# More edge columns fetched by SyncE and ScalarE, byte offsets for their rows, and deeper buffers in a four-layer graph network

## The chip, the cores and the metric

The kernel runs on one core of a Trainium2 chip. Its time is the device time of one execution in microseconds (us), the median of several. Engine names as in the profile: PE is TensorE, DVE is VectorE, ACT is ScalarE, POOL is GpSimd, SP is SyncE. "SPq" and "ACTq" in a row are the instruction streams of SP and ACT where they start DMAs.

## The reference

Four graph layers on 12500 nodes of 64 features, with a layer norm after each. There are 212500 edges, sorted by destination. Every layer gathers a row for each edge by its source and sums over the edges of a destination:

```python
x = _layernorm(x + _L0_gnn_ref(x, src, dst), axis=-1)   # sum of x[src] / sqrt(deg_out*deg_in)
x = _layernorm(x + _L1_gnn_ref(x, edge_index, edge_attr_16, ...), axis=-1)   # attention, 4 heads
x = _layernorm(x + _L2_gnn_ref(x, edge_index, ...), axis=-1)                 # plain sum of x[src]
x = _layernorm(x + _L3_gnn_ref(x, node_vec1, src, dst, edge_weight1, edge_attr_64, ...), axis=-1)  # transformer
```

The last layer also needs a small network of three 64x64 matrix products on the 64 features of each edge (`silu`, `silu`, linear). It depends on no node, so the kernel computes it beside layer three.

## The kernel before

The edges are padded and laid out as 128 partitions by 1664 columns (`COLS`), cut into 26 chunks of 64 columns (`CHUNKS`, `STEP`). Each layer is a stage. Stage 1 is `first_phase` (it also counts degrees, by matmuls on one-hot matrices), stage 2 `attention_phase`, stage 3 `sum_phase` with the edge network in `network_extra`, stage 4 `transformer_phase`. Between them stand a short carry phase, which passes partial sums from one partition to the next (`carry_row`, L784), and node phases (L876, L886).

Within a stage the source rows of one column (128 rows of 256 or 288 bytes) are fetched by one indirect DMA of POOL: L298 in stages 1 and 3, L655 in stages 2 and 4. One or two columns of a chunk are fetched without POOL. Column 63 is fetched by SP and column 62 by ACT, row by row: `near_column` loads 32 row numbers from SBUF into registers (TENSOR_LOAD, L272) and then starts 32 DMAs with a register address (L275), four times for a column. In the instruction stream such a DMA is preceded by two register instructions, FUSED_REGOPS (the row number times the row's size) and MOVE. How many columns they take:

| stage | SP | ACT | POOL | buffers |
|---|---|---|---|---|
| 1 | chunks 5 to 24 | chunks 10 to 24 | 1629 | 6 |
| 2 | chunks 0 to 25 | chunks 0 to 25 | 1612 | 2 |
| 3 | chunks 0 to 24 | chunks 9 to 24, after the whole network | 1623 | 4 |
| 4 | chunks 0 to 25 | none | 1638 | 2 |

DVE then makes a segmented scan along the 64 columns (stages 1 and 3: L311, 64 instructions for a chunk), and SP stores the 2 MB of the chunk (L337). In stages 1 and 3 SP's stream is, for each chunk: wait for the scan, store, then fetch the column of a chunk four (three) ahead. The last chunk is added column by column instead (`add_columns`, L327), so that it can follow the gather closely. The first five chunks of stage 1 (`RAW`) read the unscaled input, since the table of scaled rows is written only when the degrees are counted. Meanwhile ACT also issues zero fills of 4.2 MB for a later stage.

A buffer may be written again when its store has landed and when the scan of the *following* chunk is done, since that scan starts from this chunk's last row (`s_scan >= n - RING + 2`). In stage 2 ACT does its two exponentials of a chunk and then its column; in stage 4 DVE is busy for most of the time, with SP's store of a chunk issued after SP's next column. Stages 2 and 4 run as loops over pairs of chunks.

The order within an engine is the order of the code; there is no planner.

## Time and profile before

| what | us |
|---|---|
| median of 3 runs | 9264.43 (9264.26 to 9265.6) |
| profiled execution | 9267.57 |
| its span | 9265.8 |
| gather of stage 1, POOL | 5.3 to 2068.5 |
| gather of stage 2 | 2348.9 to 4368.1 |
| gather of stage 3 | 4590.9 to 6617.1 |
| gather of stage 4 | 6950.2 to 8997.8 |
| the node and carry phases | between and behind these |

Each of the four gathers is a nearly unbroken run of POOL instructions. The page gives busy time per engine, groups by line, and waits; since the stages have different limits, the stage boundaries above are the better guide. A timeline row with `x128` is one whole column fetched by SP or ACT, from its first DMA to its last.

### The profile page before, as it was taken

To read this page: it belongs to the slowest core of one execution; us is meant where nothing else is said; L and a number is where in the kernel's file an instruction comes from. 1 tells how busy PE (TensorE), PEld (TensorE's weight loads), DVE (VectorE), ACT (ScalarE), POOL (GpSimd) and SP (SyncE) were. 2 spreads that over 40 slices of the span, in tenths; PEclk is the share of its full clock that TensorE was granted. 3 is DMA by queue.
4 is the path that set the end of the run, shared out by engine and by line. 5 is a ranking of instruction groups with operands and counts; after the bars stand their busy time and mean duration, and the time that the engine had idled before them with its cause. 6 is when DMAs were issued, how large, how long until landed. Compare 5 with 4: busy or idle time off the path is not lost. (4 is left out here: it accounts for less than half of the span.)

```text
span 9265.8 us, 124035 instructions
## 1 busy us (share of the span) xinstructions
PE 2695.0 (29%) x14951; PEld 1890.7 (20%) x14951; DVE 4906.0 (53%) x13853; ACT 937.6 (10%) x1712; POOL 6804.5 (73%) x7109
## 2 busy tenths in 40 slices
PE   5533221001000000000199400000135666666661
PEld 4422111001000000000033100000023444444441
DVE  9999664222233333333512222222258999899984
ACT  5300000000000000000277300000010000000000
POOL 7777777777777777776677777777757777777764
PEclk9999999996555555555599755555567777777775
DMA  1244333351232222222356422222234444434431
GB/s 47 68 137 135 111 111 111 118 176 59 50 80 71 71 68 71 68 70 60 110 209 228 145 64 55 64 55 55 59 92 151 142 142 140 136 130 138 134 111 55
DMA packets 406783, 948.87 MB, mean 102 GB/s; under 512 B 182998, under 2 KB 203671, under 8 KB 378676
## 3 DMA queue, kind: packets, MB, share of 16 engines
q0 software_dynamic: 227200, 240.97, 13.6%
q1 hardware_dynamic: 91160, 357.93, 10.3%
q10 hardware_dynamic: 87710, 343.96, 9.9%
q14 instruction: 692, 5.67, 0.2%
q8 instruction: 21, 0.34, 0.0%
HBM read 503.61 MB, written 438.68 MB: 102 GB/s over the span
## 5 line engine op out<-in xcount | busy, mean ns | idle before, releaser
L655 POOL DMA_INDIRECT edges_rows<-table,edges_idx x3250 | 3076.1, 946 | 994.8 <-issue 994.5
L298 POOL DMA_INDIRECT edges_rows<-x,edges_src x1623 | 1531.4, 944 | 521.8 <-issue 494.9
L298 POOL DMA_INDIRECT first_rows<-table,first_src x1309 | 1256.0, 959 | 400.9 <-issue 399.0
L311 DVE TENSOR_TENSOR_SCAN edges_rows<-edges_keep,edges_rows 128x64 f32<-128x64 f32 x1600 | 386.2, 329 | 1578.8 <-DMA edges_rows<-x,edges_src 1578.8
L742 DVE TENSOR_TENSOR_SCAN edges_at<-edges_factors,edges_at 128x64 f32<-128x64 f32 x3432 | 845.3, 332 | 0.0
L311 DVE TENSOR_TENSOR_SCAN first_rows<-first_flags,first_rows 128x64 f32<-128x64 f32 x1600 | 385.8, 327 | 594.0 <-issue 546.4
L1194 DVE TENSOR_TENSOR edges_delta<-edges_rows,edges_at 128x256 f32<-128x256 f32 x26 | 11.1, 427 | 1241.2 <-DMA edges_rows<-table,edges_idx 1241.2
L1255 PE MATMUL edges_score<-edges_w_edge,edges_attr 128*128 128x32 f32 x416 | 93.9, 402 | 1930.9 <-DMA edges_attr<-in_e 1930.9
L157 PE MATMUL first_count<-first_oh_lo,first_oh_hi 128*98 128x128 bf16 x3328 | 404.2, 315 | 809.9 <-DVE first_oh_lo L131 809.9
L857 PE MATMUL carry_ps<-g_ident,carry_both 128*68 128x128 f32 (+1 forms) x10 | 3.0, 421 | 2042.9 <-DVE carry_rpk L803 2042.9
L1844 PE MATMUL edges_turned<-g_ident,edges_rows 128*128 128x128 f32 x1664 | 483.9, 380 | 311.5 <-DMA edges_rows<-table,edges_idx 221.2
L1859 PE MATMUL edges_keys<-edges_w_kv,edges_weight 128*128 128x128 f32 x1664 | 405.3, 332 | 485.6 <-DVE edges_weight L1744 484.1
L157 PEld LDWEIGHTS first_count<-first_oh_lo,first_oh_hi 128*98 128x98 bf16 x3328 | 360.3, 202 | 853.8 <-DVE first_oh_lo L131 853.8
L1255 PEld LDWEIGHTS edges_score<-edges_w_edge,edges_attr 128*128 128x128 f32 x416 | 90.6, 330 | 1934.2 <-issue 1934.2
L742 DVE TENSOR_TENSOR_SCAN edges_run<-edges_falls,edges_run,edges_rows 128x64 f32 x1664 | 438.1, 336 | 32.7 <-issue 16.3
L1847 PE MATMUL edges_turned<-g_ident,edges_at 128*64 128x128 f32 x3328 | 441.0, 351 | 0.0
L742 DVE TENSOR_TENSOR_SCAN edges_run<-edges_factors,edges_run 128x64 f32<-128x64 f32 x1728 | 428.8, 330 | 0.0
L857 PEld LDWEIGHTS carry_ps<-g_ident,carry_both 128*68 128x68 f32 (+1 forms) x10 | 1.1, 152 | 2044.2 <-DVE carry_rpk L803 2044.1
L1859 PEld LDWEIGHTS edges_keys<-edges_w_kv,edges_weight 128*128 128x128 f32 x1664 | 308.2, 231 | 530.9 <-DVE edges_weight L1744 498.7
L1844 PEld LDWEIGHTS edges_turned<-g_ident,edges_rows 128*128 128x128 f32 x1664 | 310.0, 233 | 474.7 <-issue 392.4
L131 DVE TENSOR_TENSOR first_oh_lo<-first_iota,first_flags 128x1408 bf16<-128x1408 bf16 (+1 forms) x208 | 405.1, 1948 | 0.0
L298 POOL DMA_INDIRECT first_rows<-in_x,first_src x320 | 309.1, 966 | 100.9 <-issue 97.2
(299 smaller groups left out, 6051.9 us busy)
## 6 DMA issues: line engine op xcount, KB each, us to landing
run_softmax<-edges_run SPq DMA_DIRECT2D x52, 2304.0 KB
at_dst<-first_zeros ACTq DMA_DIRECT2D x26, 4224.0 KB
edges_at<-at_dst ACTq DMA_DIRECT2D x26, 4224.0 KB
edges_rows<-table SPq DMA_DIRECT2D x3328, 0.3 KB
edges_rows<-table ACTq DMA_DIRECT2D x3328, 0.3 KB
edges_attr<-in_e ACTq DMA_DIRECT2D x26, 2048.0 KB
weight<-edges_weight ACTq DMA_DIRECT2D x26, 2048.0 KB
edges_weight<-weight SPq DMA_DIRECT2D x26, 2048.0 KB
```

The source lines that it names most:

```text
L131: nc.vector.tensor_tensor(hist["oh_lo"][:, s, 0:own, :], hist["iota"][:, :].unsqueeze(1).to_broadcast([P, own, P]), bc(lo, P), ALU.is_equa ...
L157: last = nc.tensor.matmul(hist["count"][0:HI, c0:c0 + P], hist["oh_hi"][:, s, u, :], hist["oh_lo"][:, s, u, :], start=False, stop=False, s ...
L298: pool.indirect_dma_start(out=rows[:, k, u, :], out_offset=None, in_=table, in_offset=bass.IndirectOffsetOnAxis(ap=src[:, ch * STEP + u:ch ...
L311: last = nc.vector.tensor_tensor_scan(out=line, data0=keep, data1=line, initial=rows[:, (ch - 1) % ring, STEP - 1, f:f + 1] if ch else 0.0 ...
L655: pool.indirect_dma_start(out=rows[:, slot, u, 0:width], out_offset=None, in_=table, in_offset=bass.IndirectOffsetOnAxis(ap=idx[:, slot, u ...
L742: return nc.vector.tensor_tensor_scan(out=flat[:, ds(f + rw, STEP, rw)], data0=keep, data1=dflat[:, ds(df, STEP, dw)], initial=flat[:, ds( ...
L857: last = nc.tensor.transpose(ps[0:sums, n * P:(n + 1) * P], both[:, plane, :], g["ident"][:, :])
L1194: step(nc.vector.tensor_tensor(fall, rows[:, h, :, FEAT:FEAT + HEADS], at[:, h, 1:STEP + 1, :], ALU.add))
L1255: last = nc.tensor.matmul(score[:, h, k * 8 * HEADS:(k + 1) * 8 * HEADS], attr[:, h, k, :], w_edge[:, :], start=True, stop=True)
L1844: nc.tensor.matmul(out, rows[:, h, j:j + 2, :].rearrange("p a f -> p (a f)"), g["ident"][:, :], start=True, stop=False, skip_group_check=True)
L1847: last = nc.tensor.matmul(out[a * FEAT:(a + 1) * FEAT, :], at[:, h, 1 + j + a, FEAT:2 * FEAT], g["ident"][:, :], start=False, stop=a == 1, ...
L1859: last = nc.tensor.matmul(bank[:, i % 2, k * P:(k + 1) * P], weight[:, h, 4 * i + k, :], w_kv[:, part * P:(part + 1) * P], start=True, sto ...
```

## The change

Six things change.

1. The row numbers are replaced by byte offsets, made once in stage 1 by DVE and kept in DRAM (`offset_sum`, `offset_softmax`). The table is addressed as flat bytes, so each row's DMA needs only MOVE before it, no FUSED_REGOPS.
2. The number of columns depends on the chunk (`by_sp`, `by_act`). SP takes a second column in every chunk with `ch % 4 == 3`; in stage 1 it also takes one column of chunks 0 to 3 and two of chunk 4, before the degree count is stored. ACT takes a second column in chunks with `ch % 6 == 4` in stages 1 and 2. Counted over the chunks:

| stage | SP before, now | ACT before, now | POOL before, now |
|---|---|---|---|
| 1 | 20, 31 | 15, 18 | 1629, 1615 |
| 2 | 26, 32 | 26, 30 | 1612, 1602 |
| 3 | 25, 31 | 16, 25 | 1623, 1608 |
| 4 | 26, 32 | 0, 0 | 1638, 1632 |

3. Stage 2 has four row buffers; the sources and the offsets of the whole stage lie in SBUF. SP fetches three chunks ahead, ACT two.
4. In stage 3 ACT fetches the column of chunk n in 8 pieces of 16 rows, between the activations of the network's chunk n.
5. The last row of a scanned chunk is copied (`last_row`), so that its buffer may be written again one scan earlier (`s_saved >= n - RING + 1`).
6. The loops of stages 2 and 4 and of the network on ACT are unrolled. The first 64 columns of the sources are loaded ahead of the rest.

```diff
-def near_column(eng, kind, nc, number, out, table, sem):
-    for q in range(0, P, LOADS):
-        _, at = nc.values_load_multi_w_load_instructions(number[:, q:q + LOADS], engines=[kind], min_val=0,
-                                                         max_val=NPAD - 1, skip_runtime_bounds_check_because=IN_RANGE)
-        for k in range(LOADS):
-            eng.dma_start(out[q + k:q + k + 1, :], table[ds(at[k], 1), :]).then_inc(sem, 16)
+def by_sp(stage, ch):
+    if ch == CHUNKS - 1 and stage in (1, 3):
+        return 0
+    if stage == 1 and ch < RAW:
+        return 1 + (ch == RAW - 1)
+    return 1 + (ch % 4 == 3)
+
+def by_act(stage, ch):
+    if ch == CHUNKS - 1 and stage in (1, 3) or stage == 1 and ch < NEAR or stage == 4:
+        return 0
+    return 1 + (ch % 6 == 4 and stage < 3)
+
+def near_rows(eng, kind, nc, number, out, table, sem, first, count):
+    width = out.shape[1]
+    flat = table.rearrange("n f -> (n f)").bitcast(U8)
+    rows = out.bitcast(U8)
+    _, at = nc.values_load_multi_w_load_instructions(number[:, first:first + count], engines=[kind], min_val=0,
+                                                     max_val=(NPAD - 1) * 4 * width, skip_runtime_bounds_check_because=IN_RANGE)
+    for k in range(count):
+        eng.dma_start(rows[first + k:first + k + 1, :], flat[ds(at[k], 4 * width)].unsqueeze(0)).then_inc(sem, 16)
...
 def scan_ring(...)
+    dve.wait_ge(s_scan, ch + 1)
+    nc.vector.tensor_copy(last_row[:, ch % 2, :], rows[:, k, STEP - 1, :]).then_inc(s_saved, 1)
...
 (stage 1, SP)
+            def fetch_near(n):
+                k = n % RING
+                sp.wait_ge(s_near[n % 2], 16 * (n // 2 + 1))
+                for i in range(by_sp(1, n)):
+                    sp_column(sp, nc, t.near[:, 0, n % 2, i * P:(i + 1) * P], rows[:, k, STEP - 1 - i, :],
+                              io["x"] if n < RAW else dram["table0"], s_by_sp[k])
+                load_near(n + 2)
...
+            for n in range(RAW):
+                fetch_near(n)
             sp.wait_ge(s_counts, 1)
...
-                        sp.wait_ge(s_scan, n - RING + 2)
-                    sp_column(sp, nc, t.near[:, n % 2, :], rows[:, k, STEP - 1, :], dram["table0"], s_by_sp[k])
+                        sp.wait_ge(s_saved, n - RING + 1)
+                    fetch_near(n)
...
 (stage 2, SP and ACT)
+            def fetch(n):
+                if n < CHUNKS:
+                    k = n % RING2
+                    if n >= RING2:
+                        sp.wait_ge(s_scan, n - RING2 + 3)
+                    for i in range(by_sp(2, n)):
+                        sp_column(sp, nc, near[:, number_row(n, i):number_row(n, i + 1)], rows[:, k, STEP - 1 - i, :], dram["table1"], s_by_sp[k])
...
 (stage 3, ACT)
-            work["act"](act)
-            for n in range(NEAR3, CHUNKS - 1):
-                act_column(act, nc, near[:, (CHUNKS + n) * P:(CHUNKS + n + 1) * P], rows[:, n % RING3, STEP - 2, :], table,
-                           s_by_act[n % RING3])
+            def start(n):
+                if n < CHUNKS - 1 and n >= RING3:
+                    act.wait_ge(s_out[n % RING3], 16 * (n // RING3))
+                    act.wait_ge(s_saved, n - RING3 + 1)
+            def fetch(n, piece):
+                if n < CHUNKS - 1:
+                    act_rows(act, nc, near[:, number_row(n, by_sp(3, n)):number_row(n, by_sp(3, n) + 1)],
+                             rows[:, n % RING3, STEP - by_sp(3, n) - 1, :], table, s_by_act[n % RING3], piece * PIECE, PIECE)
+            work["act"](act, start, fetch)
...
 (stage 3, network_extra, in the loop over q of one chunk)
+                if q < SUBS:
+                    fetch(ch, q)
...
 (stage 4, SP)
-                    sp_column(sp, nc, near[:, h, :], rows[:, h, STEP - 1, :], dram["table3"], s_by_sp[h])
+                    fetch(ch + 2, h)
```

On SP at the beginning of stage 1, the kernel before has the loads, then the waits of the degree count (L377), and no column. These are its first rows.

```order
L373 DMA first_src<-in_src 128x1664
L374 DMA first_x<-in_x 128x6272
L377 DMA count_src<-first_counts 98x128
L380 DMA first_deg<-count_src 128x98
L384 DMA table<-first_x 128x896 x7
L388 DMA first_near<-in_near 1x128 x2
L337 DMA run_sum<-first_rows 128x4096 x2
L272 TENSOR_LOAD first_near
```

The changed kernel at the same place: `first_offset` is the tile of row numbers, `offset_sum` the byte offsets in DRAM, `in_x` the unscaled input.

```order
L419 DMA first_src<-in_src 128x64
L420 DMA first_src<-in_src 128x1600
L421 DMA first_x<-in_x 128x6272
L423 DMA first_offset<-in_near 78x128
L426 DMA offset_sum<-first_offset 78x128
L426 DMA offset_softmax<-first_offset 78x128
L431 DMA first_near<-offset_sum 1x256 x2
L313 TENSOR_LOAD first_near
L316 DMA first_rows<-in_x 1x256 x32
```

The 24 pieces of 32 rows of chunks 0 to 4 now stand ahead of the store of the degree count (`count_src`), which came third before.

On SP between two chunks of stage 1, the kernel before has this; every row's DMA has an ISA (the FUSED_REGOPS) ahead of it.

```order
L275 ISA
L275 DMA first_rows<-table 1x64
L388 DMA first_near<-in_near 1x128
L337 DMA run_sum<-first_rows 128x4096
L272 TENSOR_LOAD first_near
L275 ISA
L275 DMA first_rows<-table 1x64
```

The changed kernel there, where `x32` is 32 DMAs with no ISA between them:

```order
L313 TENSOR_LOAD first_near
L316 DMA first_rows<-table 1x256 x32
L431 DMA first_near<-offset_sum 1x256
L381 DMA run_sum<-first_rows 128x4096
L313 TENSOR_LOAD first_near
L316 DMA first_rows<-table 1x256 x32
```

The ISA instructions are gone. Between two stores stand four such pairs of TENSOR_LOAD and DMAs as before, and eight in each fourth chunk.

On ACT at the end of a network chunk in stage 3, the kernel before has only activations (`edges_hid`, `edges_weight`), the store of the result and the load of the next input.

```order
L1366 REGISTER_ALU
L1368 ACTIVATE edges_hid<-edges_pre,edges_bias 128x512
L1375 ACTIVATE edges_weight<-edges_pre,edges_bias 128x512 x2
L1378 ISA
L1379 ISA
L1379 DMA weight<-edges_weight 128x4096
L1381 ISA
L1381 DMA edges_attr<-in_e 128x4096
L1360 REGISTER_ALU
L1362 ACTIVATE edges_hid<-edges_pre,edges_bias 128x512 x2
```

The changed kernel at the same place:

```order
L1451 ACTIVATE edges_hid<-edges_pre,edges_bias 128x512
L1458 ACTIVATE edges_weight<-edges_pre,edges_bias 128x512
L313 TENSOR_LOAD edges_near
L316 DMA edges_rows<-x 1x256 x16
L1451 ACTIVATE edges_hid<-edges_pre,edges_bias 128x512
L1458 ACTIVATE edges_weight<-edges_pre,edges_bias 128x512 x2
L1464 DMA weight<-edges_weight 128x4096
L1466 DMA edges_attr<-in_e 128x4096
L1445 ACTIVATE edges_hid<-edges_pre,edges_bias 128x512
L313 TENSOR_LOAD edges_near
L316 DMA edges_rows<-x 1x256 x16
L1445 ACTIVATE edges_hid<-edges_pre,edges_bias 128x512
```

Eight times in a chunk a TENSOR_LOAD of 16 numbers and 16 row DMAs have come between the activations; before, the columns stood behind the last chunk of the network.

## Rows read from the trace of the kernel before

**Rows 1.** Page, groups: line, engine, operation | busy us, mean ns | idle before

```profile
L655 POOL DMA_INDIRECT edges_rows<-table,edges_idx x3250 | 3076.1, 946 | 994.8 <-issue 994.5
```

**Rows 2.** Windows, POOL: stretch, length, busy (instructions), clock, DMA share, GB/s

```profile
499.70:2068.50 1568.80, 1188.96 (x1246) 1.00 0.40 129
2348.90:4368.10 2019.20, 1527.66 (x1612) 0.50 0.28 69
4590.90:6617.10 2026.20, 1531.35 (x1623) 0.64 0.35 108
6950.20:8997.80 2047.60, 1548.46 (x1638) 0.72 0.42 138
```

**Rows 3.** Waits of SP: total us, times, longest us

```profile
SPq L377 <- DVE first_counts L470: 360.1, 1, 360.1
...
SPq L1140 <- DVE edges_run L742: 238.7, 23, 78.8
```

**Rows 4.** Line L275 on SP in stage 1: ns min/median/max, first and last start

```profile
L275 SPq FUSED_REGOPS  x2560: 37/37/46, 505.3 to 2011.8; - x197
L275 SPq MOVE first_rows<-table x2560: 29/29/29, 505.4 to 2011.9; - x197
L275 SPq DMA_DIRECT2D first_rows<-table x2560: 224/225/1202, 505.5 to 2012.0; - x197
```

**Rows 5.** Line L272 on SP in the same stretch

```profile
L272 SPq TENSOR_LOAD <-first_near x80: 2054/2146/7501, 499.3 to 1996.7; - x80
```

**Rows 6.** Timeline of SP in stage 1: start us, us, instructions

```profile
505.45 66.75 SPq L275 DMA_DIRECT2D first_rows<-table  x128
...
572.54 0.36 SPq L337 DMA_DIRECT2D run_sum<-first_rows  x1
579.18 66.56 SPq L275 DMA_DIRECT2D first_rows<-table  x128
...
1944.65 67.53 SPq L275 DMA_DIRECT2D first_rows<-table  x128
```

**Rows 7.** Timeline of SP in stage 3, behind the network

```profile
5275.69 59.95 SPq L275 DMA_DIRECT2D edges_rows<-x  x128
...
5342.42 59.96 SPq L275 DMA_DIRECT2D edges_rows<-x  x128
```

**Rows 8.** Timeline of DVE at the end of stage 1

```profile
2013.31 15.58 DVE L311 TENSOR_TENSOR_SCAN first_rows<-first_flags,first_rows 128x64 f32<-128x64 f32 x64 [58.52 <-issue]
2028.92 10.51 DVE L327 SCALAR_TENSOR_TENSOR first_rows<-first_rows,g_keep 128x64 f32<-128x64 f32 x32
...
2070.11 2.53 DVE L327 SCALAR_TENSOR_TENSOR first_rows<-first_rows,g_keep 128x64 f32<-128x64 f32 x8 [7.48 <-DMA first_rows<-table,first_src]
```

**Rows 9.** Timeline of POOL at the same end

```profile
2076.69 0.94 POOL L784 DMA_INDIRECT carry_row<-run_sum,g_fixrow  x1 [8.16 <-SPq L753]
```

**Rows 10.** Timeline within one piece: 30 rows of SP, of ACT, behind the network

```profile
5275.69 12.21 SPq L275 DMA_DIRECT2D edges_rows<-x  x30
...
5217.30 11.87 ACTq L275 DMA_DIRECT2D edges_rows<-x  x30
```

**Rows 11.** Timeline of ACT within a network chunk of stage 3

```profile
4608.17 0.69 ACT L1375 ACTIVATE edges_weight<-edges_pre,edges_bias 128x512 f32<-128x512 f32 x1 [0.17 <-PE edges_pre L1411]
4609.03 0.69 ACT L1362 ACTIVATE edges_hid<-edges_pre,edges_bias 128x512 f32<-128x512 f32 x1 [0.17 <-PE edges_pre L1399]
```

**Rows 12.** Windows, all engines: the network's stretch, and stage 4

```profile
4600.00:5200.00 600.00, 557.07 (x1230) 235.78 (x1229) 106.63 (x455) 433.07 (x626) 453.45 (x481) 0.97 0.62 217
6950.00:8998.00 2048.00, 1300.72 (x8224) 964.93 (x8224) 1865.73 (x6068) 151.73 (x241) 1548.46 (x1638) 0.72 0.42 138
```

**Rows 13.** Timeline of POOL behind the gather of stage 3

```profile
6624.95 0.94 POOL L784 DMA_INDIRECT carry_row<-run_sum,g_fixrow  x1 [7.84 <-SPq L753]
```

**Rows 14.** Waits of ACT in stage 2

```profile
ACT edges_grows L1231 <- DVE edges_delta L1209: 1181.3, 26, 76.8
```

**Rows 15.** Timeline of DVE at a loop's turn in stage 4

```profile
7946.36 0.20 DVE L1734 COPY edges_run<-edges_run 128x68 f32<-128x68 f32 x1 [7.71 <-issue]
```

More of the change, by code:

```diff
@@ new lines, in by_sp, with by_pool, so_far @@
+def by_sp(stage, ch):
[8 more added lines that the diff above has]
+    return 1 + (ch % 6 == 4 and stage < 3)
+def by_pool(stage, ch):
+    return STEP - by_sp(stage, ch) - by_act(stage, ch)
+def so_far(by, stage, ch, ring):
+    return sum(by(stage, n) for n in range(ch % ring, ch + 1, ring))
@@ L286, in columns_before @@
-def columns_before(ch, ring, first, last):
-    return sum(first <= n < last for n in range(ch % ring, ch + 1, ring))
+    for first in range(0, P, LOADS):
+        act_rows(act, nc, number, out, table, sem, first, LOADS)
 def gather_ring(pool, ch, ring, rows, table, src, cols, s_rows, s_tail):
@@ L1225, in _, with fetch @@
             act.wait_ge(s_near, 16)
-            act_column(act, nc, near[:, CHUNKS * P:(CHUNKS + 1) * P], rows[:, 0, STEP - 2, :], dram["table1"], s_by_act[0])
-            def chunk(c, h, last):
-                ch = 2 * c + h
+            def fetch(n):
+                if n < CHUNKS:
+                    k = n % RING2
+                    if n >= RING2:
+                        act.wait_ge(s_scan, n - RING2 + 3)
+                    for i in range(by_act(2, n)):
+                        j = by_sp(2, n) + i
+                        act_column(act, nc, near[:, number_row(n, j):number_row(n, j + 1)], rows[:, k, STEP - 1 - j, :], dram["table1"],
+                                   s_by_act[k])
+            for n in range(2):
+                fetch(n)
+            for ch in range(CHUNKS):
+                h = ch % 2
                 act.wait_ge(s_exp, ch + 1)
@@ L1356, in chunk @@
             flat = out[:, h, :, :].rearrange("p k n -> p (k n)")
+            start(ch)
             for q in range(SUBS + 2):
```

357 lines of the change are left out of this document (188 added, 169 removed).

## The prediction

> **What bounds the kernel now.** I read the groups of the page first, then the windows of the four gathers, then the waits, and last the timelines of the engines that feed the same chunks as POOL. In the groups POOL's gather instructions take 946 ns each and are separated by 0.306 us (994.8 / 3250) that is called "issue", so POOL waits for nothing in them [rows 1]. The windows say the same: 2019.2 / 1612 = 1.253 us per column in stage 2, 1.248 in stage 3, 1.250 in stage 4, and 1.259 in stage 1 [rows 2]. The four gathers take 7662 us of the 9266. POOL sets the pace of each stage, and a column taken from POOL is worth 1.25 us, as long as nobody else becomes later than POOL. The reader is to see next how close the others are. In stage 1 SP starts a column every 73.7 us (505.45 to 579.18), and POOL needs 62 x 1.25 = 77.5 us for its part of a chunk [rows 2, 6]. So SP was just inside, by some 4 us per chunk. In stages 2 and 3 it has more room (waits of 238.7 us in stage 2; a pace of 66.7 us in stage 3 once the network is over) [rows 3, 7].
>
> **Parts of the change, one by one.** The sum is made against the profiled execution, 9267.6 us (span 9265.8); the median of the runs is 3.1 lower, and I subtract that at the end.
>
> *A row by byte offset.* Within a piece SP starts a row every (12.21 - 0.23) / 29 = 0.413 us and ACT every 0.401 [rows 10]. The bodies are 37 + 29 + 225 = 291 ns [rows 4], so 122 ns lie in three gaps of about 40. Without FUSED_REGOPS and its gap a row costs 0.413 - 0.037 - 0.037 = 0.339 us; if the gaps are a little larger, 0.330. On ACT 0.401 - 0.074 = 0.327. I keep both ends for SP. A column of SP in free state: 66.7 - 128 x 0.074 = 57.3 us; a second column in the same chunk 128 x 0.339 + 4 x 2.3 (TENSOR_LOAD, 2146 ns plus its gap [rows 5]) = 52.6 us.
>
> Here the Trainium skill, "DMA: Bandwidth & Descriptors", section "Issuing engines are not separate DMA queues", speaks against the change: starting DMAs from several engines saves only the sequencer's time to start them, which is usually small against the DMA. In this trace the start is the large part, since SP's 128 starts fill the whole 60 us; by the page's rule a shorter start would save nothing, which is rival 3 below.
>
> *Stage 1.* SP worked without pause from 499.3 to 2012.0, on 20 columns [rows 4 to 6]. Afterwards it has 25 for the same chunks (a second one in chunks 7, 11, 15, 19, 23). Fewer nanoseconds per row: -2560 x 0.074 = -189; five more columns: +5 x 52.6 = +263. Its last row is then issued at 2012 + 74 = 2086 (with 0.339), 2059 (with 0.330 in all 3200 rows). I take 2080. SP's pace of 73.7 contains 7 us over the free 66.7, from row DMAs that take up to 1202 ns (median 225) while the 2 MB and 4.2 MB transfers are queued [rows 4, 6, 7]; that part stays. Behind SP's last row stand: scan of chunk 24, done 16.9 us later (2028.92), 64 additions of 0.33 us = 21.0, then 4.1 to the carry, 0.4 for the new copy: 42.4 [rows 8, 9]. Before, the additions waited for POOL (7.48 us ahead of the last eight), now they wait for SP. The carry comes at 2080 + 42.4 = 2122 instead of 2076.7: **+46** (between +25 and +54). If SP were not later than POOL it would be -14 x 1.25 = -17.5. The buffers do not help: six of them let POOL run ahead, but the end needs the last column of SP. The six raw columns at the start take 6 x 52.6 = 316 us and end near 345, in a time when SP waited 360.1 us for the counts [rows 3]; nothing is added there, with 15 us to spare. Checked by pace: four chunks of POOL are 310 us and SP's five columns 4 x (57.3 + 7) + 52.6 = 310 at the least, so SP has no slack left; and it starts from behind, since the end that it sets was before only 22 us earlier than POOL's (2012 + 42.4 = 2054 against 2076.7).
>
> *Stage 2.* POOL has 10 columns less: **-12.5**. SP needs 4 x 57.3 + 52.6 = 282 us for four chunks, POOL 310. ACT had 1181.3 us of waiting for DVE [rows 14]; its double columns (about 51 us more) delay an exponential by some 35 us four times, and the four buffers cover that. Bounds: 0 if they don't, -12.5 if they do.
>
> *Stage 3.* POOL has 15 columns less: -18.8. SP: 310 against 282 plus 12 to 20 of disturbance, hidden. ACT is the question: it now fetches a column in every chunk during the network. Its chunk: in seven rounds the stream is held until two of three activations (0.86 us apart [rows 11]) are through, 12 us; 128 rows x 0.327 = 42; 8 TENSOR_LOADs of 16 numbers, which the trace does not have: 2.15 each if the price does not depend on the number (17), 1.07 if it is linear (9) [rows 5]; change between pieces 8 x 0.55 = 4.4; the two last rounds and two large DMAs 5.3. Together 73 to 81, and 2 to 4 for transfers (the DMA share was 0.62 with the network compressed into 600 us, and falls by being stretched [rows 12]): 75 to 85. I take 80. The carry then comes at 4592 + 25 x 80 + 42.4 = 6634.4, against 6625.0 before [rows 13]: **+9**. POOL alone would give 6606.2, so ACT decides from 78.9 us per chunk. At 75 it is -19, at 85 +134.
>
> On the TENSOR_LOAD the Trainium skill, "Runtime: NRT & Kernel Launch", section "Instruction fetch mechanics", says about 200 ns for each register. That would be 6.4 us for 32; the trace has 2.15, so it is not the price here. By it, 16 would cost 3.2 us, and an ACT chunk 90.
>
> *Stage 4.* POOL has 6 columns less: -7.5. DVE is busy for 1865.7 of 2048 us [rows 12] and loses 7.7 us at each turn of the loop [rows 15], which unrolling removes; so it can catch up. SP's second column delays the store of a chunk, with which ACT and DVE are served, by 52.6 us every fourth chunk. I take +3.5 for the end: **-4** (from -7.5 to +96, see rival 4).
>
> *The rest.* The copy of the last row costs 0.2 us per chunk on an idle DVE. Loading 64 source columns first saves some 3 us at the start of stages 1 and 3, but POOL does not decide the end of either in my forecast: 0. The offsets' two stores precede the raw columns only: 0.
>
> Sum: +46 - 12.5 + 9 - 4 = **+38.5**; 9267.6 + 38.5 = 9306.1 profiled, 9303 as a median.
>
> **Rivals.**
> 1. *All of it is hidden; POOL remains the bound (faster).* It needs a row of SP at 0.317 us or less in stage 1: from 499.3 the fixed part (loads, stores, disturbance) is 1512.7 - 2560 x 0.413 + 5 x 9.2 = 502, and 3200 rows must fit into 1518 - 502 = 1016 us. And ACT's chunk in stage 3 under 78.9. Then -17.5 - 12.5 - 18.8 - 7.5 = -56.3, with 2 us more from the starts: 9206. For it: gaps between instructions are not bodies, and may shrink when one instruction goes; disturbance may overlap. Against it: 0.339 is the plain arithmetic. With exactly this mechanism half true (stage 1 at 0.322, which is no change there), about 9240.
> 2. *ACT's chunk in stage 3 is 90 us.* Then the carry is at 6884, +259 instead of +9: 9553. For it: first TENSOR_LOADs next to a 2 MB transfer took up to 7.5 us [rows 5]; against: there is one such place a chunk, not eight.
> 3. *Rows are limited by transfer, not by their start.* Nothing is saved per row, five columns at 61.5 us are added in stage 1: +307 - 22 = +285 there, and 9540 or more. Against it: the median row DMA is 225 ns with a minimum of 224, and looks like an instruction, not a queue [rows 4].
> 4. *The late store in stage 4 stalls POOL.* Two buffers alone lie between SP's store and POOL's gather. DVE is busy for 1865.7 / 26 = 71.8 us of a chunk of 78.75, so 7 us of each can make up a delay [rows 12]. If none does, I put a double column at what is left of its 52.6 us after the store's own slack, some 16 us as an estimate, and six of them at +96: 9403.
>
> **How the numbers follow.** Forecast 0.45 (from 9265 to 9380, since stage 1 gives +25 to +54 and stage 3 -19 to +100 or so); rival 1 0.25, its half 0.05; rival 2 0.12; rival 3 0.05; rival 4 0.08. No change means within 0.2%, 9246 to 9283, about what a measurement of this kernel can tell. Faster: rival 1 and its half, 0.30. Same: the low edge of the forecast (ACT at 77 and SP at 0.330), 0.13. Slower 0.57. The range must reach into rival 1 and through rival 4: 9205 to 9440, and leaves out rivals 2 and 3.
>
> **What would show it.** In the changed kernel's profile: SP's timeline with 43 to 44 us per 128 rows plus loads (57 free); SP without pause from 499 to 2060-2088 with the carry of stage 1 at 2104 to 2130; DVE's last additions of stage 1 waiting for no gather of POOL; stage 2's gather 12.5 us shorter; ACT's network chunk at 75 to 85 us, and the carry of stage 3 at about 6634 plus the shift of the stages ahead. I am wrong if SP waits for scans in stage 1 (rival 1), if ACT's pace is 88 or more, or if POOL shows waits in stage 4.

## The result and the profile after

The changed kernel takes 9198.74 us (median of 4, 9196.41 to 9202.49) against 9264.53: a ratio of 0.9929, 95% interval 0.9917 to 0.9941. It is 65.8 us faster. The forecast said 9303, in a range from 9205 up, and slower. Its profiled execution took 9196.41 us (span 9194.6), 71.2 less than that of before.

The windows of the four gathers of the changed kernel, POOL alone (stretch, length, busy us, instructions, clock, DMA share, GB/s), answer to [rows 2]:

```profile
2.80:2048.00 2045.20, 1552.65 (x1615) 1.00 0.38 115
2326.30:4330.40 2004.10, 1515.29 (x1602) 0.50 0.30 70
4546.80:6554.50 2007.70, 1517.34 (x1608) 0.68 0.39 110
6887.80:8926.60 2038.80, 1541.43 (x1632) 0.70 0.40 139
```

Here the first window begins at POOL's first column; in [rows 2] it began behind the raw chunks. POOL has 45 columns less and its pace per column is what it was, so in all four stages it is still POOL that sets the time. From carry to carry (the first carry instruction on POOL behind each gather; the last row of the table goes to the end of the profiled execution):

| | before | after | difference | of it columns x 1.25 |
|---|---|---|---|---|
| start to carry of stage 1 | 2076.7 | 2056.1 | -20.6 | -17.5 |
| to carry of stage 2 | 2331.3 | 2311.1 | -20.2 | -12.5 |
| to carry of stage 3 | 2217.0 | 2195.2 | -21.8 | -18.8 |
| to carry of stage 4 | 2429.4 | 2420.8 | -8.6 | -7.5 |
| to the end | 213.2 | 213.2 | 0 | |

The columns give 56.3 us. Of the other 14.9 us, 7.6 lie between a carry and the next gather's start, 3.4 in the tails behind the gathers, and the rest in the gathers. POOL's first gather now starts at 2.8 instead of 5.3. The gather of stage 3 starts 24.1 us behind the node phase instead of 27.0, since only 64 columns of sources are loaded ahead of it. In stage 2 the start comes 2.0 us sooner behind the carry and the tail is shorter (36.7 instead of 40.0). A wait of 1.8 us in stage 1 is gone.

The rule by which the forecast read the end of stage 1 was whichever comes later: POOL's last column plus 8 us, or SP's last row plus 42.4. These are the ends in the changed kernel, SP first, then DVE, then POOL:

```profile
1909.95 54.78 SPq L316 DMA_DIRECT2D first_rows<-table  x128
...
2049.49 2.53 DVE L371 SCALAR_TENSOR_TENSOR first_rows<-first_rows,g_keep 128x64 f32<-128x64 f32 x8 [7.53 <-DMA first_rows<-table,first_src]
...
2056.10 0.94 POOL L860 DMA_INDIRECT carry_row<-run_sum,g_fixrow  x1 [8.05 <-SPq L829]
```

SP's last row is issued at 1964.5, 47 us *earlier* than before (2012.0 in [rows 4]), although there are five columns more; the forecast had 2080. DVE's last additions still wait for POOL's gather, by 7.53 us, as in [rows 8]. SP's rows and loads of stage 1 in the changed kernel (ns min/median/max), against [rows 4, 5]:

```profile
L316 SPq DMA_DIRECT2D first_rows<-table x3200: 227/228/1103, 508.5 to 1964.5; - x189
...
L313 SPq TENSOR_LOAD <-first_near x100: 2027/2132/7324, 502.4 to 1948.6; - x100
```

From the starts of the single instructions of SP, from the first TENSOR_LOAD (499.3 before, 502.4 now) to the start of the last row, I worked out where its time goes. A piece is the 32 rows behind one TENSOR_LOAD:

| SP in stage 1, us | before | after |
|---|---|---|
| median step from row to row | 0.408 | 0.322 |
| all steps within a piece at that median | 2480 x 0.408 = 1012 | 3100 x 0.322 = 998 |
| changes of piece (TENSOR_LOAD, now and then a store), with the first | 80, 331 | 100, 384 |
| the rest: steps within a piece beyond the median | 170 | 80 |
| sum | 1513 | 1462 |

Two things differ from the forecast. A row is cheaper than 0.330 to 0.339. And the rest has fallen by 90 us, where the forecast kept it.

From here on a row DMA is called slow when it takes over 0.3 us, and its excess is what it takes above the median (0.225 us before, 0.228 now). In stage 1 the excess of SP's slow rows is 149 us before and 53 us now. The expectations below have a few us more for the same sums (152, 56, and 63 where I count 57).

### The profile page after: what moved, and what is told of

The parts are those of the page before. It is cut to its first block and busy times, and to the rows that moved or that the text cites. A ratio compares the mean times of both kernels' runs of the same rounds, so it can differ in the third digit from the quotient of the medians.

```text
span 9194.6 us, 108931 instructions
## 1 busy us (share of the span) xinstructions
PE 3134.8 (34%) x14951; PEld 2026.8 (22%) x14951; DVE 4893.3 (53%) x13905; ACT 860.0 (9%) x1678; POOL 6757.9 (73%) x7064
## 5 line engine op out<-in xcount | busy, mean ns | idle before, releaser
L724 POOL DMA_INDIRECT edges_rows<-table,edges_idx x1632 | 1541.5, 945 | 501.3 <-issue 497.1
L1242 POOL DMA_INDIRECT edges_rows<-table,edges_src x1602 | 1515.4, 946 | 489.4 <-issue 488.8
L352 DVE TENSOR_TENSOR_SCAN edges_rows<-edges_keep,edges_last,edges_rows 128x64 f32<-128x64 f32 x1536 | 373.9, 327 | 1463.6 <-DMA edges_rows<-x,edges_src 1463.6
L1935 PE MATMUL edges_turned<-g_ident,edges_rows 128*128 128x128 f32 x1664 | 513.4, 400 | 389.3 <-DMA edges_rows<-table,edges_idx 298.9
L352 DVE TENSOR_TENSOR_SCAN first_rows<-first_flags,first_last,first_rows 128x64 f32<-128x64 f32 x1536 | 373.9, 327 | 498.5 <-issue 180.6
L1491 PE MATMUL edges_pre<-edges_hid,edges_fc 128*128 128x512 f32 x416 | 361.8, 966 | 789.9 <-ACT edges_hid L1445 789.8
L1938 PE MATMUL edges_turned<-g_ident,edges_at 128*64 128x128 f32 x3328 | 462.2, 366 | 0.0
L1935 PEld LDWEIGHTS edges_turned<-g_ident,edges_rows 128*128 128x128 f32 x1664 | 329.4, 248 | 565.8 <-DMA edges_rows<-table,edges_idx 314.5
L818 DVE TENSOR_TENSOR_SCAN edges_run<-edges_falls,edges_run,edges_rows 128x64 f32<-128x64 f32 x1664 | 411.7, 328 | 0.9
L1950 PE MATMUL edges_values<-edges_w_kv,edges_weight 128*128 128x128 f32 x1664 | 387.5, 322 | 0.0
```

The costliest lines, as they stand in the source:

```text
L352: last = nc.vector.tensor_tensor_scan(out=line, data0=keep, data1=line, initial=last_row[:, (ch - 1) % 2, f:f + 1] if ch else 0.0, op0=ALU ...
L724: pool.indirect_dma_start(out=rows[:, slot, u, 0:width], out_offset=None, in_=table, in_offset=bass.IndirectOffsetOnAxis(ap=idx[:, slot, u ...
L818: return nc.vector.tensor_tensor_scan(out=flat[:, ds(f + rw, STEP, rw)], data0=keep, data1=dflat[:, ds(df, STEP, dw)], initial=flat[:, ds( ...
L1242: pool.indirect_dma_start(out=rows[:, k, u, :], out_offset=None, in_=dram["table1"], in_offset=bass.IndirectOffsetOnAxis(ap=src[:, ch * ST ...
L1491: nc.tensor.matmul(pre[1][:, r % 2, :], w[1][:, :], hid[0][:, r % 2, :], start=True, stop=True).then_inc(s_mm[1], 1)
L1935: nc.tensor.matmul(out, rows[:, h, j:j + 2, :].rearrange("p a f -> p (a f)"), g["ident"][:, :], start=True, stop=False, skip_group_check=True)
```

## The experiments

**Row numbers again.** All columns and buffers stay, but the register instruction is back before each row, and the table is no longer seen as bytes (DVE passes the row numbers on as they are).

```diff
-        eng.dma_start(rows[first + k:first + k + 1, :], flat[ds(at[k], 4 * width)].unsqueeze(0)).then_inc(sem, 16)
+        eng.dma_start(out[first + k:first + k + 1, :], table[ds(at[k], 1), :]).then_inc(sem, 16)
```

> The changed kernel with row numbers again instead of byte offsets, so FUSED_REGOPS stands before each row's DMA; all column counts and buffers as changed. Theory A (the cheaper row is what lets SP and ACT take the columns): a row of SP is 0.408 us again instead of 0.322. In stage 1 the 25 columns take 1462 + 3200 x 0.086 = 1737 us or more, SP's last row is issued at 2240 to 2360 instead of 1964, the carry stands at 2280 to 2400 instead of 2056. Stages 2, 3 and 4: SP needs about 328 us for five columns against 310 of POOL, so +60 to +110 in each. Total 9600 to 9850. Theory B (the row's price hardly matters, SP had spare time): carry of stage 1 within 20 us of 2056, total under 9260. On the disturbance: if the form of the DMA (bytes) made rows pass the zero fills more cheaply, a fill costs SP's rows 7 us here again; if it is the schedule, it costs 2 to 3 us as in the changed kernel.

Measured: 10054.13 us, 855 more than the changed kernel (ratio to before 1.0853, 1.0831 to 1.0874). The direction of theory A, but over its range of 9600 to 9850. Stage 1 came as it said (carry at 2394, 338 us later); stages 2, 3 and 4 cost 137, 130 and 251 us instead of 60 to 110 each. What theory A left out is that POOL then stands still, in stages 1, 3 and 4. The gather of stage 1 in this kernel (group by line, then a row of its timeline):

```profile
L337 POOL DMA_INDIRECT first_rows<-table,first_src x1232 | 1181.2, 959 | 547.8 <-issue 374.7 <-DMA run_sum<-first_rows 173.0
```

```profile
1558.67 0.94 POOL L337 DMA_INDIRECT first_rows<-table,first_src  x1 [50.66 <-DMA run_sum<-first_rows]
```

It waits some 51 us for SP's store, once in four chunks: SP's five columns take 308 + 51 = 359 us where POOL needs 308. In stage 4 it stands still once in four chunks too, for 36 to 44 us, and waits there for its indices, which SP loads behind its double column. In stage 2 POOL is not held, but the tail behind it is 174 us instead of 37. The slow rows of SP in stage 1 have 128 us of excess again.

**The columns undone.** One column of SP and one of ACT per chunk; the bytes and buffers stay.

```diff
     if stage == 1 and ch < RAW:
-        return 1 + (ch == RAW - 1)
-    return 1 + (ch % 4 == 3)
+        return 0
+    return 1
...
-    return 1 + (ch % 6 == 4 and stage < 3)
+    return 1
```

> The changed kernel with one column of SP and one of ACT per chunk again (stage 1: SP from chunk 5, ACT from chunk 10; ACT in stage 3 still in every chunk; stage 4 SP only). POOL has 6493 columns instead of 6457. Theory A (every column taken from POOL is worth its 1.25 us): +36 x 1.25 = +45, that is 14 x 1.25 = 17.5 in stage 1, 12.5 in stage 2, 7.5 each in stages 3 and 4: 9244. Theory B (a part of the gain comes from less waiting at stage ends, not from the columns): stage tails move too, and the total differs from +45 by over 10 us.

Measured: 9241.59 us, 42.9 more than the changed kernel, 45 expected (ratio to before 0.9976, 0.9966 to 0.9986). Theory A: by stage it is 17, 13, 7 and 6 us for 14, 10, 6 and 6 columns, so a column is worth about 1.25 us wherever it is taken, and the tails move by under 1 us.

**The earlier release undone.** The waits on `s_saved` of POOL, SP and ACT in stages 1 and 3 ask for one more chunk.

```diff
-                    pool.wait_ge(s_saved, ch - RING + 1)
+                    pool.wait_ge(s_saved, ch - RING + 2)
```

> The changed kernel, but a buffer of stages 1 and 3 is written again only when the following chunk is scanned, as before (the copy of the last row stays). Theory A (POOL had buffers to spare): no change, 9196 to 9203. Rival (the earlier release lets ACT start behind its zero fill at once, which is why SP's rows are less disturbed): the excess of SP's slow rows in stage 1 goes from 56 us back to 100 to 150 us, while the total still moves by less than 10 us. Other rival (POOL needs the earlier release): POOL waits before chunks, +10 us or more in stage 1 or 3.

Measured: 9211.77 us, 13.0 more than the changed kernel. The last rival is right, and the place is a single one: when POOL comes to chunk 6, the first buffer's second use, the scan of chunk 1 is not done. POOL's timeline there:

```profile
503.10 0.94 POOL L339 DMA_INDIRECT first_rows<-table,first_src  x1 [15.82 <-DVE first_last L358]
```

The kernel before waited there for 1.8 us, since its POOL came some 10 us later (six columns more and a later start). So against the kernel before the release is worth 1.8 us; the 13 us are what its absence would cost with the shorter raw chunks. The slow rows of SP have 71 us of excess here, 53 in the changed kernel and 149 before, so the release is not why they fell, in the main.

**The byte offsets alone**, in the kernel before: the same edit of the row's DMA, with offsets made by DVE in stage 1, and nothing else.

```diff
-            eng.dma_start(out[q + k:q + k + 1, :], table[ds(at[k], 1), :]).then_inc(sem, 16)
+            eng.dma_start(out[q + k:q + k + 1, :], flat[ds(at[k], 4 * width)].unsqueeze(0)).then_inc(sem, 16)
```

> The kernel before with the byte offsets alone: same columns, buffers and loops. Theory A: POOL sets the time, SP and ACT only wait longer, so 9262 to 9268; SP's last row of stage 1 is still bound to the scans it waits for. A row is 0.322 us on SP and 0.325 on ACT. On the disturbance: if the form of the DMA is what makes rows pass a zero fill more cheaply, the slow rows of SP fall from 10 a fill with 7 us of excess to 2 or 3 us; if it is the schedule of the changed kernel, they stay at about 7 us a fill.

Measured: 9265.61 us, no change (ratio 1.0001, 0.9992 to 1.0011). The slow row DMAs of SP had 149 us of excess in the kernel before and have 57 here; behind a zero fill from 816 us on it is at most 3 us instead of 7, with one exception of 7.5 us. The cheaper row alone buys nothing, it makes room.

**Seen as bytes, but addressed by number**, again in the kernel before: a register instruction (ALU_OP) stands before each row, and the row is 1x256 bytes. The row numbers take the same way through DVE as in the last run.

```diff
+    flat = table.bitcast(U8)
+    out = out.bitcast(U8)
...
-            eng.dma_start(out[q + k:q + k + 1, :], table[ds(at[k], 1), :]).then_inc(sem, 16)
+            eng.dma_start(out[q + k:q + k + 1, :], flat[ds(at[k], 1), :]).then_inc(sem, 16)
```

> The kernel before with the tables seen as bytes (a row is 1x256 bytes), but addressed by row number, so that one register instruction stands between two row DMAs again. It tells apart two readings of the run with byte offsets alone, in which SP's slow rows in stage 1 fell from 152 to 63 us of excess. Reading 1, the view as bytes is what helps: 2 to 3 us per zero fill, 60 to 80 us in all, with rows of about 0.37 to 0.41 us. Reading 2, the register instruction hurts (with it SP's stream meets the fills differently): 7 us per fill, 140 to 160 us in all. The total stays at 9262 to 9268 in both, since POOL sets the time and SP's pace, 74 us or less, is inside POOL's 77.

Measured: 9265.24 us in one run; the slow rows have 144 us of excess, 7 us behind most fills. Reading 2: the register instruction, not the view, goes with the slow rows. One fill shows it. First the row DMAs of this kernel from 1401 to 1417 us, then those of the kernel with byte offsets alone from 1149 to 1165, each 16 us at the start of a fill:

```profile
L280 SPq DMA_DIRECT2D first_rows<-table x16: 228/940/1092, 1400.8 to 1414.7; - x16
```

```profile
L280 SPq DMA_DIRECT2D first_rows<-table x32: 228/246/1024, 1150.1 to 1162.6; - x32
```

With the register instruction a row takes 940 ns at the median while the fill is written, without it 246, and SP gets 32 rows through instead of 16. It is so over all the fills from 800 us on: of SP's rows that start 1 to 13.5 us behind a fill's issue, the median is 0.94 us in the kernel before, 0.95 here and 0.93 with row numbers again, but 0.25 with byte offsets alone and in the changed kernel.

The register instruction is not the whole condition, though. With byte offsets alone, at the fill of 1550 us, which is issued together with a 2 MB store of SP, the rows take 1.05 us without it. Nor did any run put an instruction of another kind, as long as this one, between the rows.

**All zero fills first**, in the kernel before.

```diff
+            for ch in range(CHUNKS):
+                act.dma_start(wide[:, ch * z:(ch + 1) * z, :], zero_row.to_broadcast([P, z, ZROWS * QROW])).then_inc(s_zeros, 16)
             for ch in range(CHUNKS):
...
-                act.dma_start(wide[:, ch * z:(ch + 1) * z, :], zero_row.to_broadcast([P, z, ZROWS * QROW])).then_inc(s_zeros, 16)
```

> The kernel before with all 26 zero fills of ACT in stage 1 issued together ahead of the chunks (from about 370 us), instead of one behind each chunk. If the fills are what slows SP's rows, then from the point where they have landed (370 + 26 x 12.5 = 700 us or so) no row DMA of SP takes over 0.3 us, apart from a few behind its own stores, and the pace of a column falls from 73.7 to 66.7 us. If it is SP's own 2 MB stores or POOL's gather, the 10 slow rows per column remain. The total: 9255 to 9290, since the burst of fills delays rows at 500 to 700 us.

Measured: 9502.84 us in one run, a price that I had not seen. The starts of the 26 fills hold ACT's stream for 290 us:

```profile
366.56 290.11 ACTq L590 DMA_DIRECT2D at_dst<-first_zeros  x26
```

ACT's first square root of the node factors stands behind them at 656.7 us (419.2 before), so the first scans come late, and POOL waits 246.8 us for the scan of chunk 1 before it may use the first buffer again. The disputed point is clear: SP has 11 slow rows with 6 us of excess in all of stage 1, against 217 with 149 us, and ten of the 11 stand behind the one last fill at 924 us. A column comes every 66.8 us at the median, as in stage 3 [rows 7], where it was 74.2 in the kernel before. SP's own 2 MB stores, still there, don't slow its rows.

**Two more second columns of SP in stage 1**, in the changed kernel.

```diff
-    return 1 + (ch % 4 == 3)
+    return 1 + (ch % 3 == 2 if stage == 1 else ch % 4 == 3)
```

> The changed kernel with two more columns of SP in stage 1 (a second one in chunks 5, 8, 11, 14, 17, 20 and 23: seven instead of five). It tests the rule by which the forecast read the end of stage 1: SP's last row, then 42.4 us of scan and additions, then the carry, or POOL's last column plus 8 us, whichever is later. SP's last row was issued at 1964.5 and has some 50 us to spare; two columns of 52 us bring it to 2068, the carry to 2111 instead of 2056, so +54 in stage 1 and 9253 in all. Rival (SP had waits in stage 1 that soak up the columns): carry at 2054 to 2060, total 9196.

Measured: 9283.15 us, +84.4 (ratio to before 1.0021, 1.0011 to 1.0031). SP's last column, then the carry:

```profile
2048.03 55.54 SPq L316 DMA_DIRECT2D first_rows<-table  x128
...
2145.56 0.94 POOL L860 DMA_INDIRECT carry_row<-run_sum,g_fixrow  x1 [100.20 <-SPq L829]
```

2103.6 + 42.0 = 2145.6: the rule for the end holds. The last row is 35 us later than expected, so a second column costs SP about 70 us of its stream, not 52. The changed kernel has room for 49 us there (2056.1 - 42.1 - 1964.5), so by this estimate a sixth second column would already have cost some 20 us.

**One register instruction more on SP in stage 1**, the changed kernel otherwise.

```diff
-        eng.dma_start(rows[...], flat[ds(at[k], 4 * width)].unsqueeze(0)).then_inc(sem, 16)
+        eng.dma_start(rows[...], flat[ds((at[k] & 0xFFFFFF), 4 * width)].unsqueeze(0)).then_inc(sem, 16)
```

> The changed kernel with one more register instruction per row (the byte offset AND 0xFFFFFF, which leaves it as it is) on SP in stage 1 alone. All addresses, columns and the view as bytes stay. Theory A (the register instruction costs its own time and makes the rows that meet a zero fill slow): rows of 0.39 us instead of 0.322 (+3200 x 0.070 = 224 us on SP's stream), and 7 us of slow rows per fill instead of 2 to 3 (+60 to +110). SP's last row at 2250 to 2300 instead of 1964.5, carry 42.3 later, stage 1 longer by 235 to 290, total 9435 to 9490. Theory B (only its own time): last row at 2190, carry at 2232, total 9375.

Measured: 9464.97 us, +266 (ratio to before 1.0216, 1.0195 to 1.0236): theory A. The row step is 0.392 us, the slow rows have 120 us of excess against 53, and SP's last column ends here:

```profile
2216.25 65.05 SPq L328 DMA_DIRECT2D first_rows<-table  x128
...
2323.40 0.94 POOL L877 DMA_INDIRECT carry_row<-run_sum,g_fixrow  x1 [148.22 <-SPq L846]
```

One instruction of 33 ns and its gap, before each of the 3968 rows that SP fetches in stage 1, turn the gain of the whole change into a loss. POOL stands still four times on the way, for 129 us in all. The rows behind fills are slow again (0.91 us at the median), but not behind all: at the fills of 1064, 1123 and 2120 us nearly all rows take 0.23 us with the instruction there.

**The same instruction on ACT in stage 3.** The same edit, in the pieces of 16 rows.

> The changed kernel with the same register instruction on ACT in stage 3 alone. ACT's network chunk took 73 us, five of which are slow rows. Theory A: 128 x 0.07 = 9 us more and some more slow rows make it 83 to 86 us; ACT then decides the stage from 78.8 us on: carry of stage 3 at 4563 + 25 x 84 + 42 = 6705 instead of 6562, total 9320 to 9370. Rival (the extra instruction hides behind PE's work, or between the activations): chunk under 79 us, total 9199.

Measured: 9198.53 us, no change; the rival. ACT's chunk is 75.0 us on average instead of 72.4 (75.0 instead of 71.1 at the median), under the 78.9 from which it would decide. It costs 3 to 4 us a chunk, not 9. Part of ACT's time was waiting for buffers anyway (two chunks of the changed kernel take 100 and 96 us behind late stores, and none in this one takes over 78).

**ACT's columns in stage 4.** From here on the experiments look for a faster version. ACT fetches 16 rows of the next chunk's column after each of its eight copies.

```diff
                                          ACT.Copy).then_inc(s_v, 1)
+                    fetch(n, i)
```

> The changed kernel with a part in stage 4: ACT fetches one column of each chunk from 1 on, 16 rows after each of its eight copies from PSUM, one chunk ahead. POOL has 25 columns less there, 31 us. Theory A (ACT has idle time between its copies, waiting 1359 us for PE in that stage, and a piece of 16 rows is 6.4 us): -25 to -31 us, 9168 to 9174. Rival (the copies come 5 us apart in pairs, so pieces of 6.4 us delay them, then PE and DVE, and DVE with 72 of 78 us busy has no room): DVE or PE becomes the bound of stage 4, gain under 10 us or a loss.

Measured: 9276.28 us, 77.5 more than the changed kernel (ratio to before 1.0014, 1.0005 to 1.0023); neither reason was right. POOL stands still once in four chunks:

```profile
7503.96 0.94 POOL L724 DMA_INDIRECT edges_rows<-table,edges_idx  x1 [0.30 <-issue]
7531.02 0.94 POOL L724 DMA_INDIRECT edges_rows<-table,edges_idx  x1 [26.12 <-DMA edges_idx<-in_src]
```

It waits for its own indices, which SP loads behind its double column, with a price of 22 us each. This is akin to the forecast's rival 4, but what comes late is the load of the indices, not the store. Here the load behind a double column is issued 8 us ahead of POOL's chunk, and POOL starts when it has landed; in the changed kernel it is issued some 30 us or more ahead. That DVE and PE have room for ACT's pieces is seen in the run with one column each below.

**More second columns in stage 2, on top of it.**

```diff
+    return 1 + (ch % 3 == 2 if stage == 2 else ch % 4 == 3)
...
+    return 1 + (ch % 6 == 4 and stage == 1 or ch % 4 == 1 and stage == 2)
```

> As the kernel with ACT's columns in stage 4, and in stage 2 SP takes a second column in every third chunk (8 instead of 6) and ACT in every fourth (7 instead of 4): 5 columns less for POOL. Theory A (SP and ACT have room there, SP waited 266 us): another -6 us, 9162 to 9168. Rival (ACT's double columns delay its exponential and so DVE more often): stage 2 no faster or slower by up to 10 us.

Measured: 9275.94 us, no different from the last (in chunks 5 and 17 ACT's second column is read with another chunk's offsets; the sums come out wrong, the number of rows is the same). Stage 2's gather is 6.6 us shorter and its tail 1.4 us longer; the gain is within the scatter of the runs.

**One column of SP and one of ACT per chunk in stage 4**, in the kernel with ACT's columns there.

```diff
+    if stage == 4:
+        return 1
     return 1 + (ch % 4 == 3)
```

> The kernel with ACT's columns in stage 4, in which POOL stood still for 22 us in each four chunks, now with one column of SP per chunk there and no second one (POOL 1613 columns against 1632 of the changed kernel and 1607). Theory A (what stalled POOL was SP: its source numbers for the chunk after next are loaded only behind its column, and the second column of 52 us makes its round of four chunks 330 us long): the stalls go, POOL's gather in stage 4 is 1613 x 1.25 = 2016 us, the total 9175. Rival (ACT's pieces delay PE and DVE): stalls of 15 us or more remain in each four chunks and the total stays over 9220.

Measured: 9175.50 us (ratio 0.9905, 0.9890 to 0.9920), theory A to the microsecond. POOL's gather of stage 4 is unbroken:

```profile
6888.10:8904.10 2016.00, 1524.15 (x1613) 0.75 0.45 140
```

**SP's second columns kept, its offsets in four buffers**, again with ACT's columns in stage 4.

```diff
-        near = m.sb("near", [1, 2, 3, P], U32)
+        near = m.sb("near", [1, 4, 3, P], U32)
...
+                    load_near(ch + 4)
```

> The kernel with ACT's columns in stage 4 and SP's second columns kept, but SP's byte offsets in four buffers, loaded four chunks ahead. Before, SP waited 13 to 23 us in each chunk for them (337 us in stage 4), since they were queued behind its own 2 MB store and load. Theory A: SP's round of four chunks falls from 330 us to 4 x 60 + 52 = 292, inside POOL's 309; the stalls go and POOL has 1607 columns: 9168. Rival (the wait only moves to the first TENSOR_LOAD or to the index load, or ACT is the bound): POOL still stands for 10 us or more in each four chunks, total over 9200.

Measured: 9246.30 us, the rival. The 337 us of waiting for offsets are gone (3.3 us), and POOL still stands for 16 us once in four chunks. SP's timeline says why:

```profile
7700.29 0.43 SPq L1721 DMA_DIRECT2D edges_idx<-in_src  x1
...
7709.56 123.30 SPq L316 DMA_DIRECT2D edges_rows<-table  x256
...
7833.62 0.43 SPq L1721 DMA_DIRECT2D edges_idx<-in_src  x1
```

The double column takes 123 us (107 with two buffers, 100 in the changed kernel), and two index loads are 133 us apart, where two buffers let POOL run only a chunk ahead. Most of the wait has come back in another form: SP's slow rows in stage 4 have 246 us of excess instead of 56, and its TENSOR_LOADs 47 us, now that in these four chunks a column starts 3 to 7 us behind the start of SP's 2 MB load and not 8 to 24.

**The same, with stage 2's second columns** at SP 8 and ACT 7, none in the same chunk.

> As the last, and in stage 2 SP's second column in every third chunk (8 instead of 6) and ACT's in chunks 1, 4, 7, 13, 16, 19 and 25 (7 instead of 4): POOL 5 columns less there. Theory A: 6 us less than with the offsets in four buffers, 9162. Rival (the double columns of ACT and SP reach DVE late, four buffers are too few): stage 2 no faster than in the changed kernel.

Measured: 9241.40 us, 4.9 less than the last, 6 expected.

**The parts that paid, together**: one column each in stage 4, stage 2 as in the last, one second column of SP more in stage 3.

```diff
+    if stage == 2:
+        return 1 + (ch % 3 == 2)
+    return 1 + (ch % 4 == 3 or ch == 1 and stage == 3)
...
+    return 1 + (ch % 6 == 4 and stage == 1 or (ch % 6 == 1 or ch % 12 == 4) and stage == 2)
```

> The version with ACT's columns in stage 4 and one column of SP per chunk there, with the second columns of stage 2 that paid (SP 8, ACT 7), and one second column of SP more in stage 3 (chunk 1). POOL has 6432 columns. From the 9175.5 of the version with one column each: -4.9 as measured for stage 2, -1.25 for stage 3: 9169. Rival: the early second column of SP in stage 3 binds its end: up to +10.

Measured: 9171.27 us (9167.61 to 9173.51; ratio to before 0.9900, 0.9883 to 0.9916). It beats both kernels, the changed one by 27.5 us; its window of stage 2:

```profile
2327.60:4325.50 1997.90, 1510.72 (x1597) 0.50 0.32 69
```

## Why the prediction was wrong

The forecast was slower, by its likeliest case; its rival 1, all of it hidden, is what happened, with a chance of 0.25 and a time of 9206, 7 us above the measured one. Two steps failed: in stage 1 the disturbance that "stays" (point 3), and in stage 3 ACT's chunk (point 6). Of the 110 us between forecast and profile, stage 1 makes 67 (+46 forecast, -20.6 measured) and stage 3 makes 31 (+9, -21.8).

1. *What bounds the kernel.* Right. POOL waits for nothing, and a column is worth 1.25 us (42.9 us for 36 columns). The 7662 us for the four gathers are the windows of [rows 2], without the raw chunks.

2. *A row by byte offset, 0.330 to 0.339 us.* Too high: 0.322. The step is not the sum of its bodies with equal gaps; one instruction and its gap take 86 ns on SP (0.408 to 0.322), where the forecast had 74 to 83. The starting figure of 0.413 was also 5 ns high: it was read from 30 rows of stage 3, and the median in stage 1 is 0.408. With both, the rows of stage 1 cost 14 us less than before (3200 x 0.322 against 2560 x 0.408), where the forecast had 18 us more (3200 x 0.336 against 2560 x 0.413). That is 32 us.

3. *"That part stays."* This is the step that failed: the forecast carried 7 us of disturbance per chunk over unchanged. What SP's steps take beyond their median fell from 170 us to 80. The fills are its cause (6 us of slow rows left with the fills out of the way), and it depends on the instruction before the row's DMA (144 us with a register instruction and the byte view, 57 without it; 120 against 53 in the changed kernel). [rows 4] had shown its size, a maximum of 1202 ns against a median of 225, but not its number of rows nor what it hangs on. The forecast's own parts give 2012 + 18 + 46 = 2076, which it took as 2080. With 32 us less for the rows, 90 less for the disturbance, 7 more for the changes of piece (53 instead of 46) and a start 3 us later, the sum closes: 1964; measured 1964.5. With the rows at their true price alone, and this part unchanged, the last row would come at 2044 and the carry at 2086, still 10 us later than before. So it is this step that gave stage 1 its wrong sign.

4. *The end of stage 1: the later of two, with 42.4 us behind SP's last row.* Right: 42.0 to 42.1 us in the three kernels in which SP decides. The rival's condition was wrong in its figure, though: it asked for a row of 0.317 us or less, with an unchanged disturbance. At 0.322 SP was within the bound by 49 us. So rival 1 came true by another way than its own arithmetic, though it named an overlapping disturbance among its reasons.

5. *Stage 2: -12.5.* Right for the columns; 7.7 us more came from its start (2.0), its tail (3.3) and the gather, which the forecast did not price.

6. *Stage 3: ACT's chunk of 80 us, +9.* Measured 72.4 us, -21.8. This is the second failed step. A TENSOR_LOAD of 16 numbers takes 1.19 us (32: 2.13), so it goes nearly with the number, at the low end of the forecast. And the activations hardly hold the stream, for which the forecast had 12 us:

```profile
5010.52 0.69 ACT L1445 ACTIVATE edges_hid<-edges_pre,edges_bias 128x512 f32<-128x512 f32 x1 [5.13 <-issue]
5011.11 0.68 ACT L1451 ACTIVATE edges_hid<-edges_pre,edges_bias 128x512 f32<-128x512 f32 x1
5011.68 0.69 ACT L1458 ACTIVATE edges_weight<-edges_pre,edges_bias 128x512 f32<-128x512 f32 x1
5011.93 5.71 ACTq L316 DMA_DIRECT2D edges_rows<-x  x16
```

The first row's DMA starts 1.41 us after the first activation. That is the TENSOR_LOAD (5010.65 to 5011.84) and little else: it was already running beside them. Between two pieces there are 1.75 us at the median, this load included. The 0.86 us between activations in [rows 11] was PE's pace, since each of them waited for PE there; here their inputs are ready and they are 0.58 apart. The 12 us of the forecast were not a cost of ACT. Against that, its slow rows have 8 us of excess a chunk, where the forecast had 2 to 4 for transfers.

7. *Stage 4: -4.* Measured -8.6, of which the columns are 7.5. POOL stood still nowhere, so the +3.5 for the end did not come. What can come late behind a double column is the load of POOL's indices; it had a price only in other kernels: 16 to 22 us each where ACT fetches in stage 4 too, 36 to 44 us with the register instruction back.

8. *Loading 64 sources first, 0; earlier release, not priced.* With POOL as the bound both count: 2.5 and 2.9 us at two starts, and 1.8 us for the release (13 if it were missing here).

Where the trace and the forecast met a page: the Trainium skill, "DMA: Bandwidth & Descriptors", section "Issuing engines are not separate DMA queues", says that the sequencer's time to start a DMA is usually small relative to the DMA. For these rows of 256 bytes the runs speak against that, since the time of the start was what paid (+855 us with the register instruction back). The page does not say that a shorter start saves nothing; that was the forecast's reading of it. The Trainium skill, "Runtime: NRT & Kernel Launch", section "Instruction fetch mechanics", has about 200 ns per register for a TENSOR_LOAD; here, from SBUF, 16 registers took 1.19 us, 74 ns each.

What stays open: why, with a register instruction between two row DMAs, the rows wait while ACT's fill is written. The runs show that it goes so behind most fills, not by which mechanism, nor what is different at the fills where it does not.

## What to carry to other kernels

Before a term "stays as it is" in a sum, ask what it depends on; one that comes from two streams meeting is not a constant of the stream that you change. When two engines are as close as here (SP's last row had 22 us to spare in stage 1), a forecast of which one binds needs the medians of many instructions, not one timeline row, and a spacing that was set by a partner's pace is not a cost of the engine. A second queue that feeds the same consumer is only as good as the loads behind its longest piece of work: look for what is issued behind it (here the indices of POOL).

## What was not expected of the hardware

- A row DMA with a register address takes 228 ns on SP's queue. While one of ACT's 4.2 MB fills was written it took 940 ns at the median with an ALU_OP before each row, and 246 ns with MOVE alone; over all fills from 800 us on, 0.95 and 0.25 us.
- TENSOR_LOAD: 2.13 us for 32 numbers on SP, 1.19 us for 16 on ACT; 4.1 to 7.1 us right behind the issue of SP's 2 MB store in stage 1.
- An activation does not hold the TENSOR_LOAD behind it: the load begins 0.1 us after the first of three activations.
